# First transfers over two queues, a shorter first slot, and the self part of the attention added by TensorE

### Which function is being tuned?

```python
t = unfold3x3(x)                                        # b, 3136, 64*9
h1 = relu(einsum('bld,dc->blc', t, W1) + b1)
s = sigmoid(einsum('blc,cd->bld', h1, W2) + b2)
h = einsum('bld,dc->blc', t * s, W3) + b3               # tokens
h = concatenate([h, txt], axis=1)                       # 3213 positions

xn = layernorm(h)
WK = pinv(W_Q)
q, k, v = xn @ W_Q, xn @ WK.T, xn @ W_V.T               # q, k: rope, then l2-normalised
attn = where(near_mask, q.k, far part through 7 Haar vectors), causal
attn = softmax((attn / sqrt(n) - mean) / std)
h = h + (attn @ v) @ W_O.T

xn = layernorm(h)
cw = top 2 of softmax(xn @ gate_w + gate_b)             # 8 experts
h = h + sum over e of cw[e] * (gelu(xn @ W1[e] + b1[e]) @ W2[e] + b2[e])
```

### What was edited?

The first part acts on the start. The transfers that the first convolution needs are issued in turn by SyncE and ScalarE, in the order of need, and the convolution waits for them in two groups: the taps of chunks 0 to 2, then the rest. Slot 0 is written out by itself, with one step of the iteration in place of three, the second convolution ahead of gates 2 to 4, and the start of the iteration between them. The steps of the other slots are renumbered, so that slot 7 has three steps in place of one. Waits on the biases of the expert layer get a semaphore of their own.

The second part acts on the attention. A matmul by the identity adds the self part to the far sums in PSUM, and VectorE's second operation writes the tile straight into h. VectorE's third operation and both copies of ScalarE go.

```diff
+def step_of(i, k):
+    return NSTEP * (i - 1) + 1 + k
...
 # SyncE
+            sp.dma_start(w1_at[0:C, 0:3], w1_in[0:C, 0:3, 0:C]).then_inc(s["d_w1"], 16)
+            sp.dma_start(xa[0][0], pair[0][:, PW:PW + XW]).then_inc(s["d_first"], 16)
+            sp.dma_start(w1_at[0:C, 3:5], w1_in[0:C, 6:9:2, 0:C]).then_inc(s["d_w1b"], 16)
             load_xc(0, 0)
...
 # TensorE, conv
-                pe.wait_ge(d_x[i % XBUF], 96 * (i // XBUF + 1))
                 if i >= 1:
+                    pe.wait_ge(d_x[i % XBUF], 96 * (i // XBUF + 1) - (0 if i % XBUF else 32))
                     pe.wait_ge(s["h1_relu"], i)
+                else:
+                    pe.wait_ge(s["d_w1"], 32)
+                    pe.wait_ge(s["d_first"], 32)
                 for k in range(CHUNKS):
+                    if i == 0 and k == 3:
+                        pe.wait_ge(s["d_w1b"], 32)
+                        pe.wait_ge(d_x[0], 64)
...
 # TensorE, slots
-            for i in range(PAIRS):
-                residual(NSTEP * i)
+            gate_in(0, 0)
+            gate_in(0, 1)
+            largest_row()
+            conv(1)
+            spread_bound()
+            gate_in(0, 2)
+            residual(0)
+            gate_in(0, 3)
+            gate_in(0, 4)
+            refine(0)
+            pe.wait_ge(s["d_tokw"], 48)
+            taps_out(0, 0)
+            taps_out(0, 1)
+            for i in range(1, PAIRS):
+                residual(step_of(i, 0))
...
 # TensorE, attention
-                    wait(pe, "y_sum", i - 1)
+                    wait(pe, "y_h", i - 1)
...
-                    pe.matmul(ps[0:TP, 4 + p, 0:256], dwT[p], vseg, start=True, stop=True).then_inc(s["y_ps"], 1)
+                    pe.matmul(ps[0:TP, 4 + p, 0:256], dwT[p], vseg, start=True, stop=False)
+                    wait(pe, "y_self2", i + 1)
+                    pe.matmul(ps[0:TP, 4 + p, 0:256], ident[0:TP, 0:TP], self_part[p], start=False, stop=True).then_inc(s["y_ps"], 1)
...
 # ScalarE, start
+            act.dma_start(w1_at[C:128, 0:3], w1_in[C:128, 3:6, 0:C]).then_inc(s["d_w1"], 16)
+            act.dma_start(xa[0][1], pair[1][:, PW:PW + XW]).then_inc(s["d_first"], 16)
+            act.dma_start(w2_sb, tok_w2).then_inc(s["d_w2"], 16)
+            act.dma_start(w1_at[C:128, 3], w1_in[C:128, 7, 0:C]).then_inc(s["d_w1b"], 16)
+            act.dma_start(xc[0][1][0:C], pair[1][C:128, 2 * PW:2 * PW + STEP]).then_inc(d_x[0], 16)
...
             hidden_layer(0)
-            for i in range(PAIRS):
+            sigmoids(0, 0)
+            sigmoids(0, 1)
+            hidden_layer(1)
+            for k in range(2, CHUNKS):
+                sigmoids(0, k)
...
 # ScalarE, attention
-                if live(i - 1):
-                    m = i - 1
-                    wait(act, "y_h", m + 1)
-                    act.activation(unit(h[0:TP, :], m), grid(new_h[q], C), ACT.Copy)\
-                       .then_inc(s["y_out"], 1)
-                if live(i - 2):
-                    m = i - 2
-                    wait(act, "y_bn", m + 1)
-                    act.activation(unit(bn, m, 6), grid(bn_u[p], 6), ACT.Copy)\
-                       .then_inc(s["y_bnc"], 1)
...
 # GpSimd, attention
-                    wait(pool, "y_h", i - 1)
+                    wait(pool, "y_ps", i - 1)
...
 # VectorE, slot 0
+            norm_rows()
+            gate(0, 0)
+            gate(0, 1)
+            first_step()
+            split_hidden(1)
+            gate(0, 2)
+            residual(0)
+            gate(0, 3)
+            refine(0)
+            gate(0, 4)
...
 # VectorE, attention
-                            ins = dve.bn_stats(bn_u[q][:, b * 6:(b + 1) * 6], new_h[q][:, b * C:(b + 1) * C])
+                            ins = dve.bn_stats(unit(bn, m, 6)[:, b], unit(h[0:TP, :], m)[:, b])
...
-                    dve.tensor_tensor(far_part[p], far_part[p], ps[0:TP, 4 + p, 0:256], ALU.add).then_inc(s["y_sum"], 1)
+                    dve.tensor_tensor(h[0:TP, i * B * C:(i + 1) * B * C], far_part[p], ps[0:TP, 4 + p, 0:256], ALU.add)\
+                       .then_inc(s["y_h"], 1)
                 stats(1)
-                if live(i):
-                    wait(dve, "y_sum", i + 1)
-                    wait(dve, "y_self2", i + 1)
-                    wait(dve, "y_out", i - 1)
-                    dve.tensor_tensor(new_h[p], far_part[p], self_part[p], ALU.add).then_inc(s["y_h"], 1)
```

More of the change, by code:

```diff
@@ L371, in build @@
         self_part = [work[0:TP, 3816 + i * 256:3816 + (i + 1) * 256] for i in range(2)]
-        new_h = [work[0:TP, 4328 + i * 256:4328 + (i + 1) * 256] for i in range(2)]
-        bn_u = [work[0:TP, 4840 + i * 24:4840 + (i + 1) * 24] for i in range(2)]
         TU = 2 * TP
@@ L397, in build @@
         carry_rows = nc.dram_tensor("carry_rows", [TT, B * C], F32, kind="Internal").ap()
-        names = """d_small d_w1 d_tokw d_w2 d_x0 d_x1 d_x2 d_txt d_pin d_table d_later d_segr d_rows d_carry
+        names = """d_small d_w1 d_w1b d_first d_b12 d_w2 d_ebias d_tokw d_x0 d_x1 d_x2 d_txt d_pin d_table d_later d_segr d_rows d_carry
         d_ffnw d_ffn2 d_cw0 d_cw1 d_cwr0 d_cwr1 d_cwr2 d_cwr3 d_cwr4 d_cwr5 d_cwr6 d_cwr7 d_out
@@ L405, in build @@
         f_ps f_sb f_dve f_far f_carry f_vhi f_vsb f_exp f_pow f_dhi f_dw f_known f_u
-        y_dwr y_dps y_dwt y_ps y_far y_self y_self2 y_sum y_h y_bn y_out y_bnc
+        y_dwr y_dps y_dwt y_ps y_far y_self y_self2 y_h y_bn
         g_zero g_wps g_w g_xn g_tps g_t g_ps g_logit g_dve g_exp g_cw g_cwps g_cwt e_half
@@ L457, in _ @@
             w1_at = w1_sb.rearrange("p (k c) -> p k c", c=C)
-            sp.dma_start(w1_at[0:C, 0:3], w1_in[0:C, 0:3, 0:C]).then_inc(s["d_w1"], 16)
-            sp.dma_start(w1_at[C:128, 0:3], w1_in[C:128, 3:6, 0:C]).then_inc(s["d_w1"], 16)
             def load_xa(i, side):
@@ L488, in _ @@
             sp.dma_start(wo_sb, wo_t).then_inc(s["d_pin"], 16)
-            sp.dma_start(eb1_sb, ffn_b1).then_inc(s["d_tokw"], 16)
-            sp.dma_start(gb_sb, gate_b).then_inc(s["d_tokw"], 16)
             for i in range(1, XBUF):
@@ L494, in _ @@
                     load_xc(i, side)
+                if i == 1:
+                    sp.wait_ge(s["d_small"], 16)
+                    sp.wait_ge(s["d_tokw"], 48)
+            sp.dma_start(eb1_sb, ffn_b1).then_inc(s["d_ebias"], 16)
+            sp.dma_start(gb_sb, gate_b).then_inc(s["d_ebias"], 16)
             sp.wait_ge(s["z_text"], 1)
@@ L539, in _ @@
             sp.dma_start(b2_blk, ffn_b2).then_inc(s["d_ffn2"], 16)
-            sp.wait_ge(s["y_out"], TT)
+            sp.wait_ge(s["y_h"], TT)
             weights_down(0)
@@ L610, in conv, with largest_row, spread_bound @@
                 mm.then_inc(s["h1_ps"], 1)
-            pe.wait_ge(s["d_w1"], 64)
             conv(0)
             pe.wait_ge(s["d_pin"], 64)
-            pe.wait_ge(s["d_small"], 16)
             pe.matmul(ps[0:C, 7, 192:256], wv_sb[:, 0:C], wo_sb, start=True, stop=True)
             pe.matmul(ps[0:C, 7, 0:C], a_t, a_t, start=True, stop=True).then_inc(s["p_init"], 1)
[L621 to L625, removed]
+            def largest_row():
+                pe.wait_ge(s["p_chain"], 1)
+                pe.wait_ge(s["d_small"], 16)
+                pe.transpose(ps[0:1, 7, 64:128], rowsum, ident[0:C, 0:C]).then_inc(s["p_init"], 1)
+            def spread_bound():
+                pe.wait_ge(s["p_chain"], 2)
+                pe.matmul(ps[0:C, 7, 128:129], sm("ones", 1)[:, 0:C], rowmax[0:1, :], start=True, stop=True)\
+                  .then_inc(s["p_init"], 1)
             def gate_in(i, k):
@@ L698, in refine @@
                     pe.matmul(ps[0:C, 7, 64:128], resid, xt, start=True, stop=True).then_inc(s["xn_ps"], 1)
-            pe.wait_ge(s["d_tokw"], 112)
             pe.wait_ge(s["w2_split"], CHUNKS)
-            for i in range(PAIRS):
-                residual(NSTEP * i)
+            gate_in(0, 0)
[13 more added lines that the diff above has]
+                residual(step_of(i, 0))
                 gate_in(i, 0)
@@ L706, in _ @@
                 rounds_at(i, 0)
-                refine(NSTEP * i)
+                refine(step_of(i, 0))
                 if i >= 1:
@@ L711, in _ @@
                 rounds_at(i, 1)
-                residual(NSTEP * i + 1)
+                residual(step_of(i, 1))
                 gate_in(i, 2)
@@ L715, in _ @@
                 rounds_at(i, 2)
-                refine(NSTEP * i + 1)
+                refine(step_of(i, 1))
                 if i + 1 < PAIRS:
                     conv(i + 1)
-                residual(NSTEP * i + 2)
+                residual(step_of(i, 2))
                 rounds_at(i, 3)
                 gate_in(i, 4)
-                refine(NSTEP * i + 2)
+                refine(step_of(i, 2))
                 if i >= 1:
@@ L1000, in rounds_at @@
                     round_out_of(ROUND_AT[i, place])
-            act.wait_ge(s["d_tokw"], 112)
+            w1_in = tok_w1.rearrange("p (k c) -> p k c", c=128)
+            w1_at = w1_sb.rearrange("p (k c) -> p k c", c=C)
```

(71 more changed lines are left out.)

### What does the profiler show before the change?

How to read it: one execution, slowest core, us unless ns; L and a number is a source line. 1 busy time by engine, 2 the same in 40 slices (tenths; PEclk the granted TensorE clock), 3 DMA queues, 4 the chain that set the end, 5 groups by cost and what they waited for, 6 DMA issues and landing times.

```text
span 673.9 us, 10039 instructions
## 1 busy us (share of the span) xinstructions
PE 587.3 (87%) x3597; PEld 336.8 (50%) x3597; DVE 462.2 (69%) x1142; ACT 357.2 (53%) x826; POOL 39.6 (6%) x63
## 2 busy tenths in 40 slices
PE   4899999999999657872488489899999999999997
PEld 1555555455555333332245288655555555555554
DVE  1467777678888797766799957577555555555553
ACT  1254545477777649703354433655655555555553
POOL 0000000000000000000477400000000000000000
PEclk9599999999999858985655555799999999999999
DMA  5422632222220002000100005166666576666660
GB/s 147 112 64 69 208 90 65 64 65 65 65 65 1 1 0 82 0 5 0 31 1 2 0 0 223 72 224 236 249 224 233 213 285 238 243 237 235 232 232 21
DMA packets 30397, 77.48 MB, mean 115 GB/s; under 512 B 18331, under 2 KB 22200, under 8 KB 26488
## 3 DMA queue, kind: packets, MB, share of 16 engines
q1 hardware_dynamic: 30347, 76.83, 33.2%
HBM read 73.09 MB, written 3.74 MB: 114 GB/s over the span
## 4 chain that ended last, share of the span: by engine, by line
PE 74%; DVE 19%; ACT 3%; issue 2%; SPq 1%; DMA 0%; DVEq 0%; ACTq 0%
PE ps L885 15%; PE ps L896 14%; PE ps L608 9%; PE ps L648 9%; PE ps L637 7%; PE ps L909 4%; PE ps L774 3%; PE ps L906 3%; PE ps L677 3%; DVE work L1538 3%; DVE work L1521 2%; PE ps L861 2%; DVE work L1527 1%; DVE work L1532 1%; PE ps L852 1%
## 5 line engine op out<-in xcount | busy, mean ns | idle before, releaser
L1136 ACT ACTIVATE vx<-ps,bias 128x448 f32<-128x448 f32 x232 | 128.2, 635 | 95.3 <-PE ps L885 95.3
L1653 DVE TENSOR_TENSOR vx<-vx 128x448 f32<-128x448 f32 x232 | 132.4, 620 | 63.7 <-ACT vx L1136 62.0
L885 PE MATMUL ps<-stack_f,wts_f 64*128 64x224 f32 x928 | 105.6, 367 | 1.8 <-ACT vx L1136 1.0
L958 ACT ACTIVATE work<-ps,bias 128x448 f32<-128x448 f32 x140 | 78.3, 637 | 43.5 <-PE ps L637 43.5
L896 PE MATMUL ps<-vx 128*64 128x448 f32 x464 | 100.4, 552 | 0.0
L1248 DVE TENSOR_TENSOR work<-work,vx 128x448 f32<-128x448 f32 x140 | 79.9, 615 | 22.5 <-ACT work L958 22.4
L885 PEld LDWEIGHTS ps<-stack_f,wts_f 64*128 64x128 f32 x928 | 75.7, 187 | 33.4 <-ACT vx L1136 21.5
L608 PE MATMUL ps<-vx,wts_f 128*64 128x448 f32 x280 | 62.8, 588 | 9.3 <-DMA vx<-in_pair_dram 9.3
L648 PE MATMUL ps<-work,w_sb 128*64 128x448 f32 x280 | 59.7, 558 | 0.0
L896 PEld LDWEIGHTS ps<-vx 128*64 128x64 f32 x464 | 28.3, 136 | 43.0 <-issue 42.8
L608 PEld LDWEIGHTS ps<-vx,wts_f 128*64 128x64 f32 x280 | 18.9, 144 | 44.3 <-issue 43.8
(11 more groups left out here) (234 smaller groups left out, 885.7 us busy)
## 6 DMA issues: line engine op xcount, KB each, us to landing
vx<-cw_rows SPq DMA_DIRECT2D x29, 1792.0 KB, 7.3
vx<-in_pair_dram SPq DMA_DIRECT2D x28, 291.0 KB, 3.2
vx<-in_pair_dram SPq DMA_DIRECT2D x56, 116.0 KB, 3.5
out_dram<-h SPq DMA_DIRECT2D x28, 112.0 KB
work<-in_table_dram SPq DMA_DIRECT2D x1, 1780.0 KB, 10.2
work<-in_table_dram SPq DMA_DIRECT2D x1, 839.0 KB, 4.4
cw_rows<-stack_f SPq DMA_DIRECT2D x7, 56.0 KB, 1.8
wts_f<-in_tok_w_dram SPq DMA_DIRECT2D x1, 320.0 KB, 3.2
```

Of the source, the lines that this page charges most:

```text
L885: mm = pe.matmul(ps[:, q, 0:UN].rearrange("p (n s c) -> p n s c", s=2, c=TP)[:, :, side], ew1_c[rows, e * HID:(e + 1) * HID], all_t[rows, ...
L958: act.activation(gates[2 * k + side], ps[:, 1 + g % 2 * 2 + side, 0:UN], ACT.Sigmoid, bias=b2_sb[:, k:k + 1]).then_inc(s["s_sig"], 1)
L1136: act.activation(act_g[e], ps[:, e % 4, 0:UN], ACT.Gelu, bias=eb1_sb[:, e:e + 1]).then_inc(s["e_g"], 1)
L1653: dve.tensor_tensor(g4, g4, cw_b[m % 2][:, :, e], ALU.mult).then_inc(s["e_gm"], 1)
```

### How fast was the old version?

| what | before |
|---|---|
| time, median of 3 runs | 674.6 us (674.17 to 675.0) |
| the profiled execution's own time | 675.72 us |
| its span | 673.9 us |
| PE busy | 587.3 us (87%) |
| DVE busy | 462.2 us (69%) |
| ACT busy | 357.2 us (53%) |
| POOL busy | 39.6 us (6%) |
| chain that ended last | PE 74%, DVE 19%, ACT 3% |
| granted TensorE clock, 20.3 to 28.2 us | 0.50 |
| granted TensorE clock, 37.6 to 81 us | 1.00 |
| granted TensorE clock, 340 to 375 us | 0.50 |

### What did the forecast say?

The prediction took the start as bound by transfers and the norm chain, the attention loop by VectorE at 1.79 us a tile. 674.6 less 6 (start) less 5.5 (attention) gave 663 us, range 657 to 673.

### What happened to the run time?

The edit saved 2.6% of the run time.

The kernel after takes 656.9 us (median of 4 runs, 655.78 to 658.13), the one before 674.8 us beside it: a ratio of 0.9735, 95% interval 0.9715 to 0.9755.

What follows compares the result with a forecast made beforehand.

Steps and rivals of the forecast that it cites:

- two terms: Gains forecast for the two changed stretches: 6 us off the start and 5.5 us off the attention loop.
- GpSimd's size: Attention loop: GpSimd needs 0.62 and 0.73 us with gaps, 1.45 to 1.5 us a tile, binding at the full clock.
- the mean of 1.55 to 1.6 us a tile: Attention loop: mean period allowing for lost clock; 29 tiles times 0.2 us saved is 6 us, 5.5 counted.
- The other side: Attention loop: clock stays at half, TensorE binds at 2.15 us a tile, 10.5 us more, 679 us; chance of slower 0.09.
- the first taps: Start: four transfers, the first two of two queues, expected landed at about 5.3 us.
- from the gates to slot 1: Slot 0: gates begin near 14 us instead of 20.3; slot 1 about 8 us earlier, at 29.5 to 30.5 us.
- 1.7 had been counted: Slot 7: inherits two refinement steps from slot 0, costing some 1.7 us at the full clock.
- VectorE's 1.2 us: Attention loop: VectorE's work left per tile, about 1.2 us, once its third operation of 0.61 us goes.

### Why the forecast had the direction and the mechanisms, and two terms too small

**The main cause.** The change takes 674.8 us to 656.9 us in two parts that add up. The larger is the attention loop: VectorE had bound it with 1.79 us of work a tile, and its third sum, 0.61 us, went to TensorE as a product by the identity. GpSimd then binds, with 1.39 us a tile. The loop fell from 54.6 to 44.7 us. With the old start left in place and this part alone, the kernel took 664.85 us against 673.9, 9.05 us less. With the sum given back to VectorE and all else as changed, it took 666.65 us, the loop 54.2 us again. The smaller part is the start: alone it took 666.28 us, 7.6 us less (6.3 to 9.1 by the interval).

**Attention, right in mechanism and mis-sized.** The forecast said that VectorE binds, that the third sum goes, that GpSimd binds next with 1.45 to 1.5 us a tile at the full clock, and that a TensorE filled at the half clock would be granted the full one. Apart from GpSimd's size all this is in the trace: 0.50 up to 325 us while the first tiles fill TensorE, 0.99 from 325 to 330 us and 1.00 after, with GpSimd alone on the chain. The Trainium skill, page "TensorE: Matmul & The Clock Gate", Part 1, has it that the throttled state is the default and that activity lifts it; the trace agrees with this order, 0.50 ahead of 1.00. The step that failed is the mean of 1.55 to 1.6 us a tile, which allowed for the clock being lost again. It was never lost in the loop, and GpSimd was quicker than forecast too: its operations of 0.62 and 0.73 us overlap a little and began anew every 1.39 us. The forecast counted 5.5 us for the loop; its stretch in the trace gave 10, and the kernel with this part alone 9.05 us (8.4 to 10.3).

**The other side that did not come.** The forecast's way to a slower kernel was a TensorE held at the half clock through the loop, at 2.15 us a tile. The first tiles show nearly that price, 2.10 us: products of 0.85 (prefix), 0.21 (segments) and 0.85 us (identity) with a turn of the weights of 0.19. It lasted three tiles.

**Start, the first taps.** The taps are the first convolution's matmuls. They were forecast to have their data at 5.3 us and began at 6.64, before 9.25: the last of their four transfers was issued from 1.54 us on and landed 4.97 us later. Two queues did not bring this: with all transfers on one queue and only the waits regrouped, the taps began at 6.49 us. The second queue paid off later, in the second convolution's data: without it TensorE waited 3.0 us and lost the clock, and the kernel took 660.65 us, a ratio of 0.9785 where the change has 0.9735. The Trainium skill, page "DMA: Bandwidth & Descriptors", section "Issuing engines are not separate DMA queues", has it that issuing from several engines saves only the sequencer's time, which is usually small beside the transfer. The trace agrees on what is saved: an issue took 0.4 to 0.8 us, mostly 0.6, and with twelve transfers moved to the second queue, nine of them from ahead of it, the last load of the second convolution was issued at 9.58 us in place of 14.55. Added up, it was not small here.

**Start, from the gates to slot 1: the other mis-sized term.** The tokenizer runs over 14 slots, and slot 0 ends where slot 1 begins; the gates are the matmuls behind its first convolution. They were forecast near 14 us and began at 14.86 (20.27 before). Slot 1 was forecast at 29.5 to 30.5 us and began at 26.33 (37.63 before). The forecast priced the rest of slot 0 at 15.5 us or more, nearly the 17.4 us of before, which ran at the half clock up to some 32 us; it took 11.5 in this trace, and 13.0 in that of the kernel with the self part back on VectorE, whose start is the same but whose clock fell at the gates. Two gains were priced too low in the sum. Two steps of the pseudoinverse's iteration moved to slot 7: put back at the end of slot 0 they delay slot 1 by 6.6 or 5.2 us, by which of these two traces it is set against, and the kernel took 662.98 us, while the later slots, slot 7 with them in it, grew by 0.9 us together, where 1.7 had been counted. And the clock: with the second convolution ahead of the later gates, TensorE is fed at 1.00 from 14.86 us on, and that convolution takes 4.06 us in place of 6.13; where the clock fell at the gates it took 4.47, back at 1.00 after 18 us. The place of the second convolution was not changed by itself, so its share is read from traces and not shown by a run. The norm chain, round trips between TensorE and VectorE that scale the matrix before the iteration, is worth less by itself: put back ahead of the gates it delays slot 1 by 2.2 or 0.8 us against the same two, and the kernel took 659.19 us.

**The sum.** 6 us were forecast for the start and 9.2 us were left of it in the trace at the attention, 7.6 us by the times of the kernel that has it alone; 5.5 us were forecast for the attention and 10 us came in the trace, 9.05 us by the times. So the attention is the larger miss, and the surer one. The likeliest time of 663 us was 6 us too high, and the measured one fell just under the range.

**What stays open.** Between the end of the slots and the attention the work is the same in all kernels, yet this stretch took 94.34 us with the old start, 95.0 to 95.5 us with the new start on two queues and 94.36 us with the new start on one. The clock goes with it, trace by trace. TensorE idles there and resumes 21.3 us after ScalarE's last copy of the slots, at 0.50 in every trace. It is granted 1.00 from some 24.4 us after that copy in the three kernels with 94.3 us, and from 26.3 to 27.3 us in the five others, the later the longer the stretch. Why the clock returns later there, and why it fell at the first gates in two traces and not in two others with the same start, no run shows.

### What carries over to other kernels?

When one engine binds a loop, give a piece of its work to one that idles there, and read the new period from the engine that comes next: here GpSimd's 1.39 us, not VectorE's 1.2 us. For TensorE price that piece at the clock that the fuller loop will have, and look whether the first tiles at the low clock already tell it. In a first slot, round trips between engines with little beside them cost several times what they cost in a full slot (two steps: 5.2 to 6.6 us at the end of slot 0, 0.9 us for all the later slots together, slot 7 among them), so count them where they stand and not by their busy time. And where a stretch begins after a pause of TensorE, do not size it from one trace: the same start ran with and without a fall of the clock, and slot 1 began anywhere from 25.3 to 27.7 us.

### What did the runs show of the hardware?

- How long TensorE stays at the half clock after a pause differed much for pauses of one length. In the kernel before it did little for 3.9 us after the first convolution and then ran at 0.50 from 20.3 to about 32 us. With the norm chain put back into the new slot it did little for 3.8 us, fell to 0.50 too, and was granted 0.95 between 20 and 22 us. After the pause the one had gates with steps of the iteration between them, the other gates and then the second convolution at once; that this is the cause was not tried by itself.
- One pause did not always have one outcome. After 1.9 us with next to no work ahead of the same gates, the clock stayed at 1.00 in two traces (the change, and its start alone) and fell to 0.50 for over 3 us in two others (the self part back on VectorE, and the steps back in slot 0).
- The idle time ahead of the attention's preparation ends at 0.50 in all eight traces, and the clock was granted 1.00 again some 3 to 6 us after TensorE resumed the same work.
- GpSimd's two operations took 0.62 and 0.73 us both beside a VectorE that was busy 7.00 of 7 us (before, 340 to 347 us) and beside one busy for 9.05 of 10 us (after, 340 to 350 us); what changed is only that GpSimd no longer waits between tiles.
